# Projecting inside the LayerNorm in the rope and causal stages, and routing behind it in the expert stage

## What was changed

The rope stage becomes one program block. A class `Projection` hooks the projection into the LayerNorm: TensorE projects two blocks behind the transposes, VectorE rotates three behind, takes the rest four behind and the low part five behind. The sums, rests and low parts stay on VectorE and are now one instruction each for q and k together; the copy of XNT into `rp_xs` is gone. q and k parts go to two DRAM tensors, so that a head's q and k take one load each in place of four DMAs. The loads of the first four heads are issued by the same SyncE queue behind the stores of block 3, and 12 of the maxima stand between the last rests and low parts.

```diff
+        project = Projection(a, g, sb, sem, buffers)
+        rope_attention(nc, g, buffers, sb, sem, project)
 ...
+    def sync(self, sp, first):
 ...
+        for m in range(NBLK):
+            b, u = divmod(m, 2)
+            sp.wait_ge(self.s_v, m + 1)
+            for gi in range(NG):
+                sp.dma_start(g["V"][NG * b + gi, u * BT:(u + 1) * BT, :].rearrange("(j p) c -> p j c", p=P),
+                             self.vs[:, u, :, gi * GH * DH:(gi + 1) * GH * DH]).then_inc(self.s_vst[u], 16)
+            sp.wait_ge(self.s_low, m + 1)
 ...
+            for w in range(PARTS):
+                sp.dma_start(g["QQ"][heads, w, :, cols], self.parts[:, h, w, 0, :]).then_inc(self.s_st[h], 16)
+            sp.dma_start(g["KK"][heads, :, :, cols].rearrange("h d w s -> (h d) w s"),
+                         self.parts[:, h, :, 1, :]).then_inc(self.s_st[h], 16)
+            if m == 3:
+                self.stored(sp, 2)
+                first()
 ...
+    def tensor(self, pe):
 ...
+        def project(m):
+            xs = XNT[:, m * BT:(m + 1) * BT]
+            pe.wait_ge(self.ln.copied, m + 1)
+            for half in range(2):
+                if m:
+                    pe.wait_ge(self.s_rd, 2 * m - 1 + half)
+                for k in (2 * half, 2 * half + 1):
+                    mm = pe.matmul(PS[:, 2 + k, :], self.W[:, k, :], xs, start=True, stop=True)
+                mm.then_inc(self.s_pj, 1)
+            pe.wait_ge(self.s_v, m)
 ...
+        def between(n):
+            if n == 0:
+                pe.wait_ge(self.s_ld, 96)
 ...
+    def vector(self, dve, maxima):
 ...
+        def between(n):
 ...
+            if n >= 3:
+                rotate(n - 3)
+                add(n - 3)
+            if n >= 4:
+                rest(n - 4)
+            if n >= 5:
+                low(n - 5)
+
+        self.ln.vector(dve, between)
+        for m in range(NBLK - 3, NBLK):
+            rotate(m)
+            add(m)
+            rest(m - 1)
+            low(m - 2)
+        maxima(0, 6)
+        rest(NBLK - 1)
+        low(NBLK - 2)
+        maxima(6, 12)
+        low(NBLK - 1)
+
+    def scalar(self, act):
+        PS, h = self.g["PS"], self.HELD
+        def values(m):
+            u = m % 2
+            act.wait_ge(self.s_pv, m + 1)
+            if m >= 2:
+                act.wait_ge(self.s_vst[u], 16 * NG * (m // 2))
+            act.activation(self.vs[:, u, :, :], PS[:, 6, :].rearrange("p (j c) -> p j c", j=TPB), ACT.Copy).then_inc(self.s_v, 1)
 ...
+            project.tensor(pe)
+            pe.wait_ge(s_qk[0][0], 16 * LOADS)
```

```diff
+    HOOK = [[], PREP[0:2], PREP[2:4], PREP[4:8], PREP[8:10], PREP[10:12], PREP[12:14], PREP[14:]]
 ...
+                sp.dma_start(w[:, :, 0, :], wqkv[:, :, 0, :]).then_inc(s_w0, 16)
+                sp.dma_start(w[:, :, 1:NP, :], wqkv[:, :, 1:NP, :]).then_inc(s_w, 16)
 ...
+                ln.tensor(pe, between)
 ...
-                pool.tensor_tensor(X[:, 0:NT, :], X[:, 0:NT, :], bc(cb[:, :], [[0, NT], [1, D]]), ALU.add).then_inc(s_xb, 1)
                 for n in range(ITERS):
+                    if n % NP == 0:
+                        xb = X[:, KT * (n // NP):KT * (n // NP + 1), :]
+                        pool.tensor_tensor(xb, xb, bc(cb[:, :], [[0, KT], [1, D]]), ALU.add).then_inc(s_xb, 1)
```

```diff
-                ln.scalar(act, lambda n: exps(0) if n == HALVES - 1 else None)
-                exps(1)
+                ln.scalar(act)
+                for r in range(len(ROUNDS)):
+                    exps(r)
 ...
-                ln.gpsimd(pool, first)
-                for j, k in both[2 * (NBLK - HALVES):]:
+                ln.gpsimd(pool)
+                pool.wait_ge(s_slot, 1)
+                for j, k in both:
                     send(0, j, k)
 ...
-                ln.vector(dve, lambda n: route(0) if n == HALVES - 1 else None)
-                route(1)
+                ln.vector(dve)
+                for r in range(len(ROUNDS)):
+                    route(r)
```

More of the change, by code:

```diff
@@ L234, in rope @@
     with ExitStack() as ctx:
-        sb, _ = stage(nc, ctx)
+        sb, sem = stage(nc, ctx)
         buffers = dict(
@@ L241, in rope @@
         )
[L242 to L307, removed]
@@ L314, in _ @@
[L314 to L328, removed]
@@ L330, in _ @@
[L330 to L343, removed]
@@ L402, in rope_attention @@
-def rope_attention(nc, g, buffers):
-    IDN, PS, QK, V, O = (g[k] for k in ("IDN", "PS", "QK", "V", "O"))
+                    mm = pe.matmul(PS[:, 6, t * P:(t + 1) * P], self.wcT[:, t, :], self.wkv[:, t, :], start=True, stop=True)
+                mm.then_inc(self.s_wt, 1)
+            else:
+                if n == 2:
+                    pe.wait_ge(self.s_w, 6)
+                project(n - 2)
+        self.ln.tensor(pe, between)
+        project(NBLK - 2)
+        project(NBLK - 1)
+        pe.wait_ge(self.s_rd, 2 * NBLK)
@@ new lines, in tensor, with gpsimd @@
+        pe.wait_ge(self.s_v, NBLK)
+    def gpsimd(self, pool):
+        pool.memset(self.ones[:, :], 1.0).then_inc(self.s_set, 1)
+        self.ln.gpsimd(pool)
+        pool.wait_ge(self.ln.normed, TPB * NBLK)
+        Q, K, VA, PR = (self.buffers[k] for k in ("Q", "K", "VA", "PR"))
+        second = slice(GH // 2, GH)
+        pool.memset(Q[0:KROWS, 1, second, :], 0.0).then_inc(self.s_set, 1)
+        pool.memset(K[0:KMAX, 1, second, :], 0.0).then_inc(self.s_set, 1)
+        pool.memset(VA[:, :, :, :, :], 0.0).then_inc(self.s_set, 1)
+        pool.wait_ge(self.s_set, 4)
+        pool.memset(VA[:, :, :, :, DH:DH + 1], 1.0).then_inc(self.s_set, 1)
+        pool.memset(PR[:, 0, :, :], 0.0).then_inc(self.s_set, 1)
+        pool.memset(PR[:, 1, :, :], 0.0).then_inc(self.s_set, 1)
@@ new lines, in scalar, with high, mid, between @@
+    def scalar(self, act):
+        PS, h = self.g["PS"], self.HELD
+        def values(m):
+            u = m % 2
+            act.wait_ge(self.s_pv, m + 1)
+            if m >= 2:
+                act.wait_ge(self.s_vst[u], 16 * NG * (m // 2))
+            act.activation(self.vs[:, u, :, :], PS[:, 6, :].rearrange("p (j c) -> p j c", j=TPB), ACT.Copy).then_inc(self.s_v, 1)
+        def high(m):
+            act.wait_ge(self.s_qk, m + 1)
+            if m >= h:
+                act.wait_ge(self.s_st[m % h], 16 * (PARTS + 1) * (m // h))
+            act.activation(self.parts[:, m % h, 0, :, :], self.qk[:, m % 2, :, :], ACT.Copy).then_inc(self.s_high, 1)
+        def mid(m):
+            act.wait_ge(self.s_res, m + 1)
+            act.activation(self.parts[:, m % h, 1, :, :], self.res[:, m % 2, :, :], ACT.Copy).then_inc(self.s_mid, 1)
+        def between(n):
+            if n >= 3:
+                values(n - 3)
+                high(n - 3)
+            if n >= 4:
+                mid(n - 4)
+        self.ln.scalar(act, between)
+        for m in range(NBLK - 3, NBLK):
+            values(m)
+            high(m)
+            mid(m - 1)
+        mid(NBLK - 1)
@@ L410, in rope_attention @@
+def rope_attention(nc, g, buffers, sb, sem, project):
+    IDN, PS, QQ, KK, V, O = (g[k] for k in ("IDN", "PS", "QQ", "KK", "V", "O"))
     ITERS = BATCH * NG
@@ new lines, in rope_attention @@
+    Q, K, VA, PR = (buffers[k] for k in ("Q", "K", "VA", "PR"))
+    vc = sb("ra_vc", [P, 2, KT, GH * DH])
+    ot = sb("ra_ot", [P, 2, BT])
+    mh = sb("ra_mh", [P, 2, PH * KT, HALVES])
+    m = sb("ra_m", [P, 2, PH * KT])
+    nm = sb("ra_nm", [PH * KT, P])
+    nr = sb("ra_nr", [PH * KT, P])
+    mp = sb("ra_mp", [PH * KT, 2, 2, PARTS, P], BF16)
+    s_qk = [[sem(f"ra_qk{p}_loaded{u}") for u in range(2)] for p in range(2)]
+    s_mr = [[sem(f"ra_max_rows{p}_{u}") for u in range(2)] for p in range(2)]
@@ new lines, in rope_attention, with behind @@
+    s_vl = [sem(f"ra_v_loaded{u}") for u in range(2)]
+    s_st = [sem(f"ra_scores_ready{p}") for p in range(2)]
+    s_exp = [sem(f"ra_exp_done{p}") for p in range(2)]
+    s_os = [sem(f"ra_o_stored{h}") for h in range(2)]
+    s_va, s_tile, s_max, s_mx, s_mp, s_pv, s_of, s_ch = (
+        sem("ra_" + n) for n in ("v_ready", "tile_ready", "tile_read", "m_ready", "m_parts", "pv_done",
+                                 "o_free", "chain"))
+    def behind(s, pair, u):
+        if pair == 0:
+            return u, s
+        return (u if s >= KT else 1 - u), (s - KT) % STEPS
@@ new lines, in rope_attention, with _, load, values @@
+    with nc.Block() as block:
+        @block.sync
+        def _(sp):
+            def load(n, pair, u):
+                for j in range(PH * pair, PH * (pair + 1)):
+                    k, q = KK[GH * n + j, :, :, :], QQ[GH * n + j, :, :, :]
+                    sp.dma_start(K[0:STK, u, j, :], bass.AP(k.tensor, k.offset, [
+                        [0, PARTS], [SEQ, PARTS * DH], [1, SEQ]])).then_inc(s_qk[pair][u], 16)
+                    sp.dma_start(Q[0:STK, u, j, :], bass.AP(q.tensor, q.offset, [
+                        [SEQ, PARTS * DH], [0, PARTS], [1, SEQ]])).then_inc(s_qk[pair][u], 16)
+            def values(n, u):
```

(256 more changed lines are left out.)

368 lines of the change are left out of this document (102 added, 266 removed).

## What the kernel has to compute

```python
# _L0_ffn_ref (src is layernorm(x)): 16 heads of 8
q = (src @ Wq);  k = (src @ Wk_c @ Wk);  v = (src @ Wv_c @ Wv)
q = _apply_rope(q, sin, cos);  k = _apply_rope(k, sin, cos)
attn = softmax(einsum('bhqd,bhkd->bhqk', q, k) / sqrt(DH))
sa = einsum('bhqk,bhkd->bhqd', attn, v) ... @ Wo
# _L1_ffn_ref (x is layernorm(x)): 14 experts, the best two of each token
probs = softmax(x @ gate_w.T);  top2_p, top2_i = top_k(probs, 2)
...
# _L1_attn_ref (x is layernorm(x)): 16 heads of 64
qkv = x @ W_qkv + b_qkv
scores = einsum('bqhi,bkhi->bhqk', Q, K) / 8 + causal mask
out = (softmax(scores) @ V) @ W_out + b_out

x = x + 0.5 * _L0_ffn_ref(_layernorm(x), ...)
x = x + _L0_attn_ref(_layernorm(x), ...)
x = x + 0.5 * _L0_ffn_ref(_layernorm(x), ...)
x = x + 0.5 * _L1_ffn_ref(_layernorm(x), ...)
x = x + _L1_attn_ref(_layernorm(x), ...)
x = x + 0.5 * _L1_ffn_ref(_layernorm(x), ...)
```

## Where the time went without the edit

| | us |
|---|---|
| time, median of 3 runs (4505.83 to 4509.27) | 4508.69 |
| profiled execution: its own time / its span | 4508.87 / 4507.1 |
| busy in the span: PE, DVE, ACT, POOL | 3921.0, 3193.2, 2059.3, 1111.6 |
| granted TensorE clock, mean | 0.929 |
| first rope stage: LayerNorm begins on VectorE / last DMA of the projection issued | 11.63 / 103.60 |
| first rope stage: loads of q, k, v issued from / to | 107.89 / 119.94 |
| one LayerNorm block, start of one normalising to the next (16.66 to 18.98) | 2.32 |
| rope projection: start of one block's first rotation to the next but one (51.66 to 65.99) | 14.33 |
| causal stage: LayerNorm begins / first scores of the softmax loop | 3010.31 / 3070.71 |
| last expert stage: first matmul behind the routing (a transpose) | 4343.20 |

### One profiled run, no edit

The page is one execution under the profiler, slowest core; times in us unless marked ns, Lnnn a source line. Parts: engine busy times, 40 slices in busy tenths (PEclk is TensorE's granted clock), DMA queues, the critical chain, the costliest instruction groups (busy, mean ns, idle before and its releaser), DMA issues. The chain is left out here.

```text
span 4507.1 us, 64224 instructions
## 1 busy us (share of the span) xinstructions
PE 3921.0 (87%) x23153; PEld 1795.7 (40%) x23153; DVE 3193.2 (71%) x6998; ACT 2059.3 (46%) x3088; POOL 1111.6 (25%) x941
## 2 busy tenths in 40 slices
PE   4899999968798859999998796858999999999866
PEld 2222222254344422222222543743444444444366
DVE  6799999827766659999997466665555555555466
ACT  3477777731145325777776311433333333333334
POOL 1000000000131110000000012653444444444456
PEclk9799999979899978999999797878999999999978
DMA  4111111120110031111111201430000000000145
GB/s 106 35 43 42 43 42 43 37 93 0 49 52 1 11 87 34 42 43 42 43 41 41 82 1 48 137 98 2 2 2 2 2 2 2 2 2 2 23 114 143
DMA packets 322812, 184.08 MB, mean 41 GB/s; under 512 B 170014, under 2 KB 282962, under 8 KB 322370
## 3 DMA queue, kind: packets, MB, share of 16 engines
q1 hardware_dynamic: 306146, 145.33, 11.9%
q0 software_dynamic: 14624, 34.37, 2.8%
q10 hardware_dynamic: 1728, 0.28, 0.0%
HBM read 109.91 MB, written 68.68 MB: 40 GB/s over the span
## 5 line engine op out<-in xcount | busy, mean ns | idle before, releaser
L645 DVE TENSOR_REDUCE ra_mh<-PS 128x1 f32<-128x512 f32 x2144 | 1341.9, 682 | 150.0 <-PE PS L523 140.9
L600 ACT ACTIVATE ra_p<-PS 128x1024 f32<-128x1024 f32 x1040 | 1011.8, 1021 | 482.3 <-PE PS L530 473.9
L523 PE MATMUL PS<-ra_k,ra_q 72*128 72x512 bf16 x2144 | 751.1, 393 | 2.3 <-DVE ra_mh L645 2.2
L539 PE MATMUL PS<-ra_p,ra_va 128*32 128x512 f32 x4192 | 570.2, 608 | 67.4 <-ACT ra_va L593 67.1
L530 PE MATMUL PS<-ra_q,ra_k 75*128 75x512 bf16 x2080 | 622.3, 380 | 1.7
L2114 ACT ACTIVATE ca_p<-PS 128x1024 f32<-128x1024 f32 (+3 forms) x384 | 310.8, 809 | 587.7 <-PE PS L2044 383.6
L2183 DVE TENSOR_REDUCE ca_mh<-PS 128x1 f32<-128x512 f32 (+3 forms) x768 | 388.3, 552 | 152.9 <-PE PS L2004 123.7
L499 POOL DMA_DIRECT2D o_heads<-ra_ot x134 | 70.3, 529 | 1663.9 <-ACT ra_ot L606 1663.6
L2149 POOL TENSOR_TENSOR ca_s<-ca_s,ca_p 128x1024 f32<-128x1024 f32 (+3 forms) x256 | 414.1, 1617 | 234.9 <-ACT ca_p L2114 229.6
L523 PEld LDWEIGHTS PS<-ra_k,ra_q 72*128 72x128 bf16 x2144 | 202.2, 97 | 660.3 <-DVE ra_mh L645 497.5
L2035 PE MATMUL PS<-ca_q,ca_k 64*128 64x512 f32 (+3 forms) x1536 | 344.4, 524 | 0.0
(11 more groups left out here) (271 smaller groups left out, 5538.9 us busy)
## 6 DMA issues: line engine op xcount, KB each, us to landing
ra_k<-qk_parts SPq DMA_DIRECT2D x136, 144.0 KB
ra_q<-qk_parts SPq DMA_DIRECT2D x408, 48.0 KB
o_heads<-ra_ot POOLq DMA_DIRECT2D x134, 128.0 KB
ao_ot<-o_heads SPq DMA_DIRECT2D x16, 1024.0 KB, 7.3
f_xg<-expert_tokens SPq DMA_DIRECT2D x56, 256.0 KB, 5.2
expert_outputs<-f_yb SPq DMA_DIRECT2D x56, 256.0 KB
qk_parts<-rp_parts SPq DMA_DIRECT2D x96, 128.0 KB, 2.4
expert_tokens<-X SPq DMA_DIRECT2D x28, 256.0 KB
```

The source lines that it names most:

```text
L523: pe.matmul(PS[:, 5 + place % 3, :], Q[0:KMAX, u, j, t * P:(t + 1) * P], K[0:KMAX, u, j, h * BT:(h + 1) * BT], start=True, stop=True).then ...
L539: mm = pe.matmul(PS[VW * j:VW * (j + 1), 4, :], VA[:, ub, step % KT, j, :], PR[:, s % 2, j, :], start=(s % KT == 0) if start is None else ...
L600: act.activation(PR[:, s % 2, PH * pair:PH * (pair + 1), :], PS[:, PH * pair:PH * (pair + 1), :], ACT.Exp, scale=float(DH) ** -0.5).then_i ...
L645: dve.tensor_reduce(mh[:, pair, c // HALVES, c % HALVES:c % HALVES + 1], PS[:, bank, :], AX.X, ALU.max).then_inc(s_max, 1)
```

## Measured

Change in run time: -1.6%.

The changed kernel takes 4434.16 us (median of 4 runs, 4431.71 to 4437.15) against 4507.6 us of the kernel before (median of 4 runs): a ratio of 0.9837 (95% interval 0.982 to 0.9854), 73 us less. The profiled execution took 4431.71 us, its span is 4429.9 us and the mean granted clock 0.936.

A forecast was written before the change was run, and what follows sets the result against it. The prediction took VectorE to set the pace of the overlapped rope stages. Gains of 56 us (rope), 15 us (causal) and 3 us for each of two expert stages sum to about 77 us, so 4432 us, range 4406 to 4462 us.

The forecast's parts named there:

- Rope stages: Both rope stages: LayerNorm, projection and loads overlap, so the first maxima come 28 us earlier in each, 56 us together.
- set the pace of the overlapped work: Rope stage: VectorE limits each block at 8.5 us, 6.2 us plus LayerNorm 2.32 us, about 68 us for eight blocks.
- The wait for the rotation table: First block of the first rope stage: 5 us waiting for the rotation table.
- The delay through SyncE's queue: Rope stage: first heads' loads between the stores of blocks 3 and 4 delay the store of v, adding 8 us.
- effectively from 102 us: First rope stage: first maxima effectively run from about 102 us, 28 us earlier than 130.10 us.
- end the projection at about 94 us: First rope stage: projection done at about 94 us, before adding 8 us for loads in SyncE's queue.
- Second rope stage: Second rope stage: should gain the same as the first, 28 us, making 56 us together.
- Causal stage: Causal stage: overlapped VectorE work and a cast back at its normal 0.4 us gain 15 us, ring latencies included.
- about 40 us of VectorE work replaces 60 us in sequence: Causal stage: about 40 us of VectorE work takes the place of 60 us in sequence, within the 15 us gain.
- Expert stages: Two expert stages: LayerNorm blocks of 2.32 us against 3.91 us, with sends delaying the first token load; 3 us gained each.
- now stand behind the first routing round: Expert stages: sixteen sends come after the first routing round and their landing delays the first token load.
- The rival, a slower kernel through TensorE's slow projections: Rope stage: TensorE takes 6.70 us for most projections, engine chain stalls, SyncE's queue holds up; some 4530 us; slower: 0.04.

## Afterwards

### Why the prediction was right in its sum and wrong in two of its terms

The main cause of the measured 73 us: in each rope stage LayerNorm, projection and the loads of the first heads run at the same time in place of one after the other. VectorE, which stood still for 30.4 us before the first maxima, now has these loads done while it still projects. With the rope stages alone put back the kernel took 4484.2 us in place of 4434.2 us, so they are worth 50 us.

**Rope stages, forecast 56 us, measured 50 us: right, by the mechanism named.** VectorE was to set the pace of the overlapped work with 8.5 us a block; it is 7.99 us. The wait for the rotation table was put at 5 us and is 4.2 us. The delay through SyncE's queue was put at 8 us; the waits on that path are 10.9 us, and 2.5 us more before the maxima. Together the maxima were to run effectively from 102 us: they start at 98.4 us with three passes of 1.14 us still between them, which makes 101.8 us. Without the delay VectorE was to end the projection at about 94 us; with the loads held back behind the last stores it ended at 89.95 us. The first output of the softmax loop left 27.9 us earlier (137.25 for 165.12). What was incomplete is, first, why the store of v is late. It was put down to its place behind the loads in one queue; with the loads issued by GpSimd instead, the store started 7.8 us earlier, but ScalarE went on only 3 us earlier and the kernel won 10 us. The transfers themselves are in each other's way: a 64 KB store took 8.4 us to land beside loads from another queue and 2.4 us without them. The Trainium skill, page "DMA: Bandwidth & Descriptors", section "Issuing engines are not separate DMA queues", says that DMAs of all issuing engines interleave on the same 16 DMA engines and that a second issuer saves only issue time; the trace agrees with the first by these two numbers, and the second fits the store that started 7.8 us earlier and let ScalarE go on only 3 us earlier. Second, the forecast laid the loads over the projection without asking what the first maxima wait for. In the kernel before, the first maxima also waited for the load of v, which they do not use, and the change moved that wait behind them and halved the number of q and k loads. With the loads held back, where nothing hides them, the first maxima still began 9.3 us after the first load was issued, in place of 22.2 us.

**Second rope stage, taken as like the first: it gained 22.7 us, not 28.** The first round of its softmax loop took 25.86 us at a mean granted clock of 0.90, where before it took 22.90 us at 1.00: TensorE stood at 0.50 (1.2 GHz) up to the loop and rose some 5 us into it, by that mean. That is 3 us; the remaining 2 us lie ahead of the first output, which came 25.8 us earlier. In the first rope stage the trace gave 2.7 us more than the earlier first output, with the same instructions behind it. That is chance as far as the runs show: from that output to the second rope stage the changed kernel took 1401.1 us and the kernel before 1403.8 us, but two further traces with the changed rope code, one with the old routing and one with the old causal stage, took 1404.3 and 1404.8 us.

**Causal stage, forecast 15 us, measured 6 us: mis-sized.** The step that failed: "about 40 us of VectorE work replaces 60 us in sequence", with 5 us for waits between the engines. VectorE's work up to the parts of the maxima is 36.4 us, and the cast beside GpSimd's addition fell from 7.02 to 0.43 us. But these parts are ready after 49.0 us, since VectorE stands still for 12.6 us: 5.2 us in all for ScalarE's q and k, and 3.41 us at once while TensorE does the sixteen products of the output bias (2.96 us), which the change puts ahead of the last score tiles. So the loop's first scores come 49.45 us after the LayerNorm's start, where the forecast needed 45 us. Then ScalarE's table load of 1.28 us, which used to lie under the maxima, stands in front of the first exponential: 7.8 us are left there and 6.7 us at the stage's end. With the causal part alone added to the kernel before, the time fell from 4508.5 to 4502.5 us.

**Expert stages, forecast 3 us each, measured 8 us each: mis-sized.** With the routing alone put back the changed kernel took 4450.0 us, 15.9 us more. The forecast set the faster LayerNorm blocks, 2.32 us each in place of 3.91 us, largely off against sixteen sends that "now stand behind the first routing round". Two things were missed. The sends run beside the second routing round on VectorE, 20.6 us, so that of their 21.9 us with landing and the load's 3.0 us only 3.5 us show at the end. And in the kernel before VectorE waited 4.43 us for TensorE's logits ahead of each routing round; now the logits of all blocks but the last are done inside the LayerNorm, and it waits 2.49 us once, for ScalarE's exponential. From the LayerNorm's start to the second round's start the last stage fell from 46.4 to 33.0 us.

So the sum, 77 us for a measured 73 us and a time right to 2 us, is closer than its terms, by luck: 9 us too much for the causal stage and 6 us too much for the rope stages stand against 10 us too little for the expert stages. The rival, a slower kernel through TensorE's slow projections, did not come: during the projection the granted clock was 1.00 from 62 to 82 us, and the eight matmuls of a block took 5.17 us in the first block and 3.6 to 3.7 us in the others, not 6.70 us.

### What to carry to other kernels

Look first at stages' starts, where no engine is full: there the sum of one engine's busy time, read from a window, is the length to which the stage can shrink by overlap while that engine's work stays as it is, and the queue that feeds the next stage tells how much of it is kept. Look also at what the first instruction of the next stage waits for: here it was a load that it did not use. Loads for the next stage that are issued early can hold up a store that the present stage waits for, even from another queue; count bytes in flight, not only the order of issue. And work taken out of a loop is not lost time if another engine has a long chain of its own to run beside it.

### What the runs showed of the hardware

A store of 64 KB landed in 2.4 us with the loads held back and in 8.4 us with them in flight from GpSimd's queue. TensorE's granted clock fell from 1.00 to 0.50 while it had no matmul for 13.07 us, and stayed at 0.50 through the first maxima. Eight products of 128 columns behind that wait took 2.08 us, where eight took 1.16 us at 1.00. The maxima can have lost little by it, since VectorE was busy nearly throughout (11.99 of 12.00 us, one maximum every 0.60 us), and the kernel before had the same 0.50 there.

A cast of 16 x 128 on VectorE took 1.53 us, and ended at 2998.06, within 0.1 us of the end of GpSimd's addition of 2.36 us that began before it (2997.99); the same cast took 0.21 us in the kernel before. The Trainium skill, page "SBUF — State Buffer", section "Who interferes with whom", says that a VectorE instruction in a mode with two ports, which a cast can enter, shares a pair of SBUF ports with GpSimd, and that whoever issues first holds the pair for the whole instruction while the other is fully blocked; this trace agrees. So does the cast of 7.02 us in the kernel before: it ended at 3047.28, and GpSimd's addition of 8.82 us, which began before it, at 3047.00.
